# Attention scores with masked keys instead of masked queries, softmax weights turned on TensorE, experts picked in ten products, and a shorter end of a Gram-Schmidt loop

## The diff under test

- `mask_q` becomes `mask_k`: four copies of the keys, interleaved so that each sequence has 128 columns (4 heads by 32 keys). `scores(t)` now does, for each sequence and row group, one product of the sequence's 32 unmasked queries by these 128 columns: 64 per half, the four row groups one after the other, all four banks in one call. A product of sequence b writes output partitions 32 x (b mod 4). The softmax layout is now queries of four sequences on the partitions.
- `turn` on DVE becomes `ex_turn`, four 128x128 transposes on PE per bank, back into the bank they came from, and `evac_ex`, a 128x512 copy out of PSUM, on ACT for banks 0 and 2 and on DVE for 1 and 3.
- `pick_experts` becomes eight products of 128 columns by 32 and two for the bias; `place_experts`, 20 small copies on DVE in four calls, puts the pieces where `expT` had them.
- The last Gram-Schmidt step keeps only its row and root; the norms of all 32 columns are applied after the transpose (`gs_turn`, `gs_unit`). `gs_diag` and `gs_last_root` go. `gse` is computed by a scalar_tensor_tensor instead of a tensor_scalar with two scalar pointers.
- The queues of all engines are put in a new order. Fillers go from 51 to 34.

The diff, without the declarations and with the queues cut to the places that the text speaks of:

```diff
-                for o in range(A):
-                    for c in range(Q):
-                        mm(picked[c * A:(c + 1) * A, o * 8:(o + 1) * 8],
-                           expw[:, o * A:(o + 1) * A], view(onehot, c * Q, [(HB, NT), (1, Q)],
-                                                            rows=EX), start=True, stop=True)
...
+                for o8 in range(A // Q):
+                    mm(picked[:, B * o8:B * o8 + B], expw[:, o8 * P:(o8 + 1) * P], onehot[:],
+                       start=True, stop=True)
+                for k in range(2):
+                    i = mm(picked[:, A * 8:A * 8 + B], expbe[:, k * P:(k + 1) * P], onehot[:],
+                           start=(k == 0), stop=(k == 1))
...
-            def scores(t, pair):
+            def scores(t):
 
                 pe.wait_ge(ld["bf"], 16)
-                for r in pair:
+                for r in range(Q):
                     pe.wait_ge(s[("hF_ready", "q_ready", "k_ready", "v_ready")[r]], t + 1)
                     mm(bank[t][SCORE_BANK[r]][:], identb[:], view(maskr, 0, [(0, HB), (1, S)]),
                        start=True, stop=False, skip_group_check=True)
...
+                pe.wait_ge(s["km_dve"], t + 1)
+                pe.wait_ge(s["km_act"], t + 1)
+                for b in range(HB):
+                    c, j = divmod(b, Q)
+                    for r in range(Q):
+                        rows_ = slice(r * A, (r + 1) * A)
+                        i = mm(bank[t][SCORE_BANK[r]][j * S:(j + 1) * S, c * P:(c + 1) * P],
+                               q32[t][rows_, b * S:(b + 1) * S], km[t][rows_, b * P:(b + 1) * P],
+                               start=False, stop=(b == HB - 1), skip_group_check=True)
+                        if b == HB - 1:
+                            i.then_inc(s[f"s_ready{t}"], 1)
...
+            def ex_turn(t, r):
+
+                pe.wait_ge(ld["eye"], 16)
+                pe.wait_ge(s[f"ex_ready{t}"], r + 1)
+                for c in range(Q):
+                    i = nc.tensor.transpose(bank[t][SCORE_BANK[r]][:, c * P:(c + 1) * P],
+                                            ex[t][:, r * HT + c * P:r * HT + (c + 1) * P],
+                                            ident[:])
+                i.then_inc(s[f"exT_pre{t}"], 1)
...
+            def mask_k(t):
+
+                act.wait_ge(s["k_ready"], t + 1)
                 for h in (2, 3):
+                    i = nc.scalar.activation(view(km[t], h * S, [(P, HB), (1, S)]),
+                                             view(k32[t], 0, [(S, HB), (1, S)]), ACT.Copy,
+                                             scale=headmask[:, h:h + 1])
+                i.then_inc(s["km_act"], 1)
...
+            def evac_ex(t, r):
+                act.wait_ge(s[f"exT_pre{t}"], r + 1)
+                nc.scalar.copy(exT[t][:, r * HT:(r + 1) * HT], bank[t][SCORE_BANK[r]][:])\
+                    .then_inc(s[f"exT_act{t}"], 1)
...
-                v.tensor_scalar(gse[:, 2 * i:2 * i + 2], view(gw, i, [(GW - i, 2)], rows=2 * R),
-                                gsr[:, c], gsr[:, c], ALU.mult, ALU.mult)\
+                v.scalar_tensor_tensor(gse[:, 2 * i:2 * i + 2],
+                                       view(gw, i, [(GW - i, 2)], rows=2 * R), gsr[:, c],
+                                       view(gsr, i, [(0, 2)], rows=2 * R), ALU.mult, ALU.mult)\
                     .then_inc(s["gs_e"], 1)
...
+            def gs_turn():
+
+                dve.wait_ge(s["gs_w"], R)
+                v.transpose(gwT[:], gw[:, R:2 * R]).then_inc(s["gs_fin"], 1)
...
+                dve.wait_ge(s["gs_n"], R)
+                v.tensor_scalar(gsl[:], gsn[:], GS_EPS, None, ALU.add).then_inc(s["gs_fin"], 1)
                 dve.wait_ge(s["gs_fin"], 2)
+                v.reciprocal(gsu[:], gsl[:]).then_inc(s["gs_fin"], 1)
                 dve.wait_ge(s["gs_fin"], 3)
+                v.tensor_tensor(gwn[:], gwT[:], gsu[:], ALU.mult).then_inc(s["gs_fin"], 1)
...
+            def place_experts(c):
+
+                dve.wait_ge(s["pick_pre"], 1)
+                for o4 in range(Q):
+                    v.tensor_copy(view(expT, o4 * 8, [(Q * 8, A // Q), (Q, NT), (1, Q)], c * A, A),
+                                  view(picked, c * Q, [(B, A // Q), (HB, NT), (1, Q)], o4 * A, A))
+                v.tensor_copy(view(expT, A * 8, [(Q, NT), (1, Q)], c * A, A),
+                              view(picked, A * 8 + c * Q, [(HB, NT), (1, Q)], c * A, A))\
+                    .then_inc(s["expT_ready"], 1)
```

More of the change, by code:

```diff
@@ L614, in _ @@
-            scores(0, (0, 1))
-            scores(0, (2, 3))
+            keep_warm(bank[0][1], 12, True, (s["hF_ready"], 1))
+            scores(0)
             hT(1)
             subtract(0, 0)
+            queries(1)
             subtract(0, 1)
             subtract(0, 2)
-            queries(1)
-            keys(1)
             values(1)
             subtract(0, 3)
+            ex_turn(0, 0)
+            ex_turn(0, 1)
+            keys(1)
             context(0, 0)
-            scores(1, (0, 1))
@@ L626, in _ @@
-            scores(1, (2, 3))
-            x1_a(0)
-            subtract(1, 0)
             context(0, 1)
+            ex_turn(0, 2)
+            ex_turn(0, 3)
             context(0, 2)
             context(0, 3)
+            x1_a(0)
+            scores(1)
+            cTt(0)
+            subtract(1, 0)
+            x1_wo(0)
             subtract(1, 1)
             subtract(1, 2)
+            ex_turn(1, 0)
+            ex_turn(1, 1)
+            ex_turn(1, 2)
             subtract(1, 3)
             context(1, 0)
-            keep_warm(bank[0][3], 2, True, (s["ex_ready0"], 3))
@@ L637, in _ @@
-            cTt(0)
-            x1_a(1)
-            x1_wo(0)
+            ex_turn(1, 3)
             context(1, 1)
@@ L829, in _ @@
             evac_h(0)
+            evac_v(0)
+            evac_q(0)
             evac_k(0)
-            evac_q(0)
-            mask_q(0)
-            evac_v(0)
+            mask_k(0)
             apply(2, 1)
@@ L836, in _ @@
             exps(0, 0)
+            exps(0, 1)
+            exps(0, 2)
+            exps(0, 3)
+            evac_ex(0, 0)
             evac_q(1)
             evac_k(1)
-            exps(0, 1)
-            mask_q(1)
+            mask_k(1)
+            evac_ex(0, 2)
             evac_v(1)
-            exps(0, 2)
-            exps(0, 3)
+            evac_c(0)
             exps(1, 0)
@@ L1299, in _ @@
             gs_update()
+            shift(2, 1)
+            mask_k(0)
+            gs_row()
+            gs_scale()
+            gs_update()
             gs_row()
@@ L1311, in _ @@
             gs_row()
-            turn(0, 0)
             gs_scale()
+            evac_ex(0, 1)
             gs_update()
             gs_row()
-            mask_q(1)
-            turn(0, 1)
+            mask_k(1)
+            gs_scale()
+            evac_ex(0, 3)
+            gs_update()
+            gs_row()
+            softmax_end(0, 0)
+            softmax_end(0, 1)
             gs_scale()
```

263 lines of the change are left out of this document (103 added, 160 removed).

## What the kernel has to compute

```
def gram_schmidt(X):
    r = X.shape[1]                      # 32
    Q = X
    for i in range(r):
        q = Q[:, i]
        q = q / (jnp.linalg.norm(q) + EPS)
        Q = Q.at[:, i].set(q)
        coeffs = q @ Q[:, i + 1:]
        Q = Q.at[:, i + 1:].add(-jnp.outer(q, coeffs))
    return Q
```

## Baseline

| | us |
|---|---|
| median of 3 runs (lowest, highest) | 142.71 (141.89, 143.29) |
| the profiled execution, device time | 140.81 |
| its span in the trace | 138.9 |
| PE busy, products | 123.9 |
| DVE busy | 79.0 |
| ACT busy | 49.7 |
| POOL busy | 49.2 |

### Its profile

The page is one execution under the profiler, slowest core; times in us unless marked ns, Lnnn a source line. Parts: engine busy times, 40 slices in busy tenths (PEclk is TensorE's granted clock), DMA queues, the critical chain, the costliest instruction groups (busy, mean ns, idle before and its releaser), DMA issues.

```text
span 138.9 us, 5318 instructions
## 1 busy us (share of the span) xinstructions
PE 123.9 (89%) x2270; PEld 83.6 (60%) x2275; DVE 79.0 (57%) x391; ACT 49.7 (36%) x88; POOL 49.2 (35%) x95
## 2 busy tenths in 40 slices
PE   6998599999986974999999759998999999999990
PEld 2335432977534432979945657955746775678790
DVE  0653336375999699933159535057986748463233
ACT  0551111118160459004078900006139755322100
POOL 8633325433448867662022220001242632410000
PEclk9999755799999999655559955559999999999559
DMA  4994000000000000000000000000000000000004
GB/s 139 291 301 168 5 0 0 2 0 5 0 0 5 0 2 7 5 5 7 5 0 5 5 5 5 0 5 5 5 2 5 0 0 0 0 0 0 5 0 153
DMA packets 2403, 3.97 MB, mean 29 GB/s; under 512 B 555, under 2 KB 1323, under 8 KB 2379
## 3 DMA queue, kind: packets, MB, share of 16 engines
q1 hardware_dynamic: 1776, 3.29, 7.4%
q10 hardware_dynamic: 603, 0.33, 0.8%
HBM read 3.10 MB, written 0.52 MB: 26 GB/s over the span
## 4 chain that ended last, share of the span: by engine, by line
PE 74%; DVE 17%; issue 5%; ACT 2%; POOL 1%; DVEq 0%; ACTq 0%
PE P L443 17%; PE P L294 8%; PE P L498 5%; PE P L492 5%; PE P L338 4%; PE P L250 3%; PE P L348 3%; PE P L538 2%; DVE st L1114 2%; PE P L521 2%; PE P L273 2%; DVE exT L1185 2%; DVE gse L1053 2%; PE P L434 2%; PE P L403 2%
## 5 line engine op out<-in xcount | busy, mean ns | idle before, releaser
L872 POOL TENSOR_TENSOR gsn<-gw,half_pos 64x1 f32<-64x1 f32 x32 | 17.4, 545 | 57.2 <-DVE gw L1044 56.9
L443 PE MATMUL P<-k,qm 32*32 32x32 f32 x1024 | 24.4, 228 | 4.1 <-issue 2.3
L443 PEld LDWEIGHTS P<-k,qm 32*32 32x32 f32 x1024 | 23.7, 142 | 6.9 <-issue 6.9
L250 PE MATMUL P<-filler 128*128 128x512 bf16 x46 | 13.4, 423 | 2.0 <-DVE filler L1232 1.2
L1177 DVE TENSOR_REDUCE mx<-P 128x16 bf16<-128x512 f32 x8 | 5.2, 686 | 16.0 <-PE P L443 16.0
L1051 DVE RECIPROCAL gsr<-gsne 64x1 f32<-64x1 f32 x32 | 4.7, 148 | 14.0 <-POOL gsne L872 14.0
L1053 DVE TENSOR_SCALAR gse<-gw,gsr 64x2 f32<-64x2 f32 x32 | 11.3, 353 | 1.2
L294 PE MATMUL P<-xF,w 128*128 128x512 f32 x16 | 11.7, 833 | 0.0
L872 POOL TENSOR_TENSOR rstd<-ve,half_neg 128x4 f32<-128x4 f32 x8 | 8.3, 1043 | 4.7 <-DVE ve L1121 4.5
L765 ACT ACTIVATE ex<-P 128x512 f32<-128x512 f32 x8 | 4.4, 596 | 14.9 <-PE P L453 14.9
L250 PEld LDWEIGHTS P<-filler 128*128 128x128 bf16 x51 | 4.8, 105 | 7.0 <-issue 2.8
(11 more groups left out here) (154 smaller groups left out, 212.2 us busy)
## 6 DMA issues: line engine op xcount, KB each, us to landing
w<-in_w SPq DMA_DIRECT2D x1, 512.0 KB, 7.0
rows<-in_rows SPq DMA_DIRECT2D x1, 384.0 KB, 6.2
w<-in_w0b SPq DMA_DIRECT2D x1, 320.0 KB, 5.2
w<-in_w SPq DMA_DIRECT2D x1, 288.0 KB, 5.7
xF<-in_xFa SPq DMA_DIRECT2D x1, 256.0 KB, 2.8
xF<-in_xFb SPq DMA_DIRECT2D x1, 256.0 KB, 4.6
w<-in_w SPq DMA_DIRECT2D x1, 256.0 KB, 6.4
out_dram<-res SPq DMA_DIRECT2D x1, 256.0 KB, 2.1
```

The source lines that it names most:

```text
L250: mm(dst[:], filler[:, 0:P], filler[:], start=first, stop=first, skip_group_check=True)
L443: i = mm(bank[t][SCORE_BANK[r]][h * S:(h + 1) * S, sl], qm[t][rows_, h * HT + b * S:h * HT + (b + 1) * S], k32[t][rows_, sl], start=False, ...
L872: return nc.gpsimd.tensor_tensor(out, a, b, op)
```

## Expected

It took the scores on PE, DVE ahead of them and the Gram-Schmidt chain as bounds; eight stage lengths summed to 118.8 us against a span of 138.9, making 120.7 for the profiled execution and 122 for a median, range 114 to 131.

## Timing with the edit

Faster: a run takes 13.2% less time than it did.

The kernel after takes 123.59 us (median of 4 executions, 122.20 to 124.37) beside 142.30 (140.48 to 143.29) for the kernel before on the same chip: 0.868 of it, 95% interval 0.847 to 0.889. The forecast was 122, range 114 to 131. Timed again on another chip, six executions have a median of 120.87 (117.66 to 122.89) beside 142.63. (Executions of this kernel differ by up to 4%; intervals leave out the slower executions of each kernel, medians leave out none.)

What follows compares the result with a forecast made beforehand.

Steps and rivals of the forecast that it cites:

- Stages 3 and 4b: scores(0) and scores(1): four row groups at once, 13.4 and 14.9 us become 5.0 each.
- from below 2.0 us: Lower bound for scores(0): 15.9 ns per record, as consecutive sequences also change the column group.
- midway clock: scores(0) taken as 5.0 us, midway between 3.4 at 2.4 GHz and 6.8 at 1.2 GHz.
- Stage 1: To the end of y1_up(0): 38.3 becomes 32.0 us, with cheaper experts and pre products back at full clock.
- Stage 2: From y1_up(0) to the first scores: 17.3 becomes 20.0 us, as POOL's 128x512 operations hold DVE and delay mask_k(0).
- Stages 4 and 5: To scores(1): 7.7 becomes 12.5 us, waiting for contexts and evac_v(1); from its end to stats(3, 0): 8.1 becomes 2.7.
- Stage 6: From stats(3, 0) to gs_vectors: 24.0 becomes 27.5 us, eleven remaining Gram-Schmidt steps now bind.
- Stage 7: The tail from gs_vectors: 15.2 becomes 14.1 us, as resp_bias(1) moves ahead of it; clock of 0.76.
- full clock, four or more at once: Rival: scores of 2.0 to 3.4 us; 117 us, 114 without the holds of DVE; chance 0.18.
- cold and starved: Rival: scores at 1.2 GHz, PE cold until scores(1), one instruction stall (+2.1); 130 us; chance 0.12.
- Two at once: Rival: only two score products run at once, 13 us per half; 138 us; chance 0.10.
- Slower: Rival: four products writing the same 32 output partitions go one at a time; 167 us; chance 0.03.

Runs made afterwards that it cites:

- e2: Kernel after with sequences reordered so four consecutive products of one row group write the same 32 output partitions; 123.4 us.
- e9: Kernel after with the row group as outermost loop of the scores, four consecutive products writing the same output partitions; 143.4 us.
- e4: Kernel after with POOL's 128x512 operation a1_gate_1(1) moved behind the next gs_root; 117.3 us.
- e5: Kernel after with the last ten Gram-Schmidt rows left out (22 of 32 rows, 21 steps); 118.5 us.
- e8: Kernel after without the twelve fillers ahead of scores(0), 24 PE instructions less; 119.7 us, timed again a median of 117.85.
- e3: Kernel after with four consecutive products of a row group on the same output partitions and only two row groups side by side; 122.2 us.
- e1: Kernel after with a dummy 128x512 product after every second of the eight expert products, four in all; 126.4 us.

## Looking back

### Why the prediction was right, and where not

The time was right to 1.3% of a median that itself moves by 2% between chips, but the stages behind it were off by +4.0, -1.1, -3.1, +0.3, -2.4, -0.1, +4.6 and +1.7, in order. What the scores and the mask gained, 6.7 us with the 0.1 of stage 5, took back over half of the 10.6 that the other stages ran over; that the sum came out so near is partly luck. The bounds named (scores by what runs at once, DVE ahead of the first scores, Gram-Schmidt at the end) held; four sizes and one wait did not.

- **Stages 3 and 4b, scores: direction right, size wrong.** The step that failed is the number at once: "four" was counted from the row groups alone, and 7.1 ran at once (15 ns a record instead of 27), because the output partitions also changed every few products (four at a time was passed in e2, 4.6 to 5, and after has them change soonest). The bound "from below 2.0 us" was the value. The midway clock was wrong too: it stayed at 1.00 in the scores of every trace but e9's. "Fewer products save nothing" is not settled: a 128-column record cost 15 ns in after, a 32-column one 15.9, but more ran at once.
- **Stage 1: the experts were right, the clock wasn't.** 2.4 us were forecast for the experts and 2.60 measured; `place_experts` lay mostly under POOL's time (its steps took 2.05 to 2.28 us beside 2.02). Where the clock stayed full, y1_up(0) came at 32.2 to 32.7 (forecast 32.0). The prediction named a clock of 1.0 after the experts as its sign; this is the sign that failed in the profiled execution, 4 us.
- **Stage 2: right for the reason given, with one hold fewer.** The mask ended behind a hold of 1.15 us, 18.9 us after y1_up(0) (forecast 20.0), and e4 removed the hold. Two of the three other holds that the walk counted show (`ve` 0.71 us instead of 0.17 beside gate_2(0), `gse` 1.22 instead of 0.21 beside gate_3(0)); beside bo(1) no operation of DVE took longer. That the fillers were as late as the mask was not seen.
- **Stages 4 and 5** were 12.76 and 2.56 against 12.5 and 2.7, but the wait named for scores(1) was not the last one. `evac_v(1)` ended at 69.01 and the fourth mask product, which needs it, began at 69.27 without a wait. The chain runs through `evac_ex(0, 2)` on ACT (0.87 us of waiting), half 0's last contexts, x1_a(0) and the mask products. So the sign "scores(1) starting when `evac_v(1)` ends" failed by 0.6 us, and the size was near for a neighbouring reason.
- **Stage 6: the bound right, the sum short by 4.6.** The Gram-Schmidt steps set gs_vectors (e5). Against the sum's terms, row 22 stood at +8.1 for +6.8, the waits behind it took 4.0 for 1.5, the nine steps 0.5 more (2.02 each for 1.96, since `gse` took 0.21 undisturbed and not 0.16), the end 0.2 more. The term that was missing is a stall for instructions with the fall of the clock behind it, which lengthened the first two: 3.8 us between after and e8. The prediction had such a stall only in its "cold" rival, at 2.1. By its own sign, Gram-Schmidt lines in the last third of the chain, the stage would have been called wrong: the chain shows PE's feed-forward lines there (L503, L497), since it follows PE over the 1.69 us that it puts down to "issue". It is e5 that decides.
- **Stage 7** was 1.7 longer, with a clock of 0.68 instead of 0.76.

Of the rivals, "full clock, four or more at once" came nearest on the scores (1.9 and 2.6 us for 2.0 to 3.4), and the fastest execution of after, 117.7, has its time; "cold and starved" had the stall and the half clock right, in other stages than it named. "Two at once" is priced by e3: 4.4 us a half at full clock, not 13. "Slower" is refuted by e2.

### What to carry to other kernels

Price small products by how many their order lets run at once: order them so that neighbours differ in input rows and, after a few, in output partitions too. When you permute a loop for a test, write out the first eight iterations and read which neighbours really differ. When one stage shrinks a lot, look at what its length had covered, here an instruction fetch and a Gram-Schmidt chain that had not been the bound; and sum a forecast by stage, since only the stages show whether a total is right for its reasons.

### What the runs showed of the hardware

- A record of a 32x32 tile with 128 columns came every 15 ns at full clock when four row groups alternated and the output partitions changed after one product of each; with a change after four products of each it came every 21 to 23 ns with four row groups, 34 with two, 60 with one. The first four of the last kind stood 109 to 134 ns apart.
- PE stood still for 1.4 to 1.7 us at the same place of the program in eight traces; with eight more instructions ahead (e1) it stood still eight earlier in the program, and 24 instructions fewer removed the stall (three traces). The instruction queue moves 16 KB pieces.
- The clock behind the experts fell in seven of twelve traces and not in five, in one program both ways, worth some 2 to 4 us of 120.
